# The turns of the attention output placed behind score units, and ahead of another tile's products

### Which function is being tuned?

```python
def attn_a(x):                       # B, S, D = 4, 512, 512; 32 heads of 16
    q, k, v = split(clip(x @ Wqkv.T, -8, 8), 3)
    q, k = layer_norm(q, q_w, q_b), layer_norm(k, k_w, k_b)
    scores = q @ k.T / sqrt(16) + slopes * (key_pos - query_pos)
    return (softmax(causal(scores)) @ v) @ Wout.T

def attn_b(x):                       # 32 heads of 16, no clip, no norm, no slopes
    q, k, v = x @ Wq.T + bq, x @ Wk.T + bk, x @ Wv.T + bv
    return (softmax(causal(q @ k.T / sqrt(16))) @ v) @ Wo.T + bo

def ffn(x):                          # 4-bit weights of width 1376 with a low-rank part
    return down(silu(gate(x)) * up(x))

x = x + attn_a(layernorm(x))
x = x + ffn(layernorm(x))
x = x + attn_b(layernorm(x))
x = x + ffn(layernorm(x))
```

### What was edited?

In steps 3 and 4 of a batch, the two turns of the attention output that stood behind the third score unit now stand behind the first and the second score unit, in TensorE's and in ScalarE's order; the products of the output weights stay behind the third. At the end of a phase, the turn of tile i + 1 is issued ahead of the products of tile i, where before two turns were followed by the products of two tiles. The list TURN_USES follows the new order.

```diff
--- before.py
+++ after.py
@@ -386,16 +386,21 @@
             def turn_uses():
                 uses = [("q1", 0, 0), ("k", 0, 0)]
                 for b, s in ALL_STEPS:
+                    sending = s in (3, 4) and b >= 1
                     if next_quad(b, s) is not None:
-                        uses += [("q1", b, next_quad(b, s)), ("k", b, next_quad(b, s))]
+                        uses.append(("q1", b, next_quad(b, s)))
+                    if sending:
+                        uses.append(("attn", b - 1, 2 * (s - 3)))
+                    if next_quad(b, s) is not None:
+                        uses.append(("k", b, next_quad(b, s)))
                     if maxed_quad(b, s) is not None:
                         uses.append(("q2", b, maxed_quad(b, s)))
+                    if sending:
+                        uses.append(("attn", b - 1, 2 * (s - 3) + 1))
                     if ending(b, s) is not None:
                         uses.append(("o",) + ending(b, s))
                     if 12 <= s < 16 and b < B:
                         uses.append(("norm", b + 1, s - 12))
-                    if s in (3, 4) and b >= 1:
-                        uses += [("attn", b - 1, 2 * (s - 3)), ("attn", b - 1, 2 * (s - 3) + 1)]
                     if s == STEPS - 1 and b + 1 < B:
                         uses += [("q1", b + 1, 0), ("k", b + 1, 0)]
                 return uses + [("attn", B - 1, i) for i in range(NT)]
@@ -659,13 +664,10 @@
                             t = pe.transpose(TURN_BANK[:, k * P:(k + 1) * P], attn[:, i, k * P:(k + 1) * P], ident[:])
                         t.then_inc(a_turned, 1)
 
-                    def output(b, m):
-                        turn_attn(b, 2 * m)
-                        turn_attn(b, 2 * m + 1)
-                        if b == 0 and m == 0:
+                    def output(b, tiles):
+                        if b == 0 and tiles[0] == 0:
                             pe.wait_ge(wo_in, 16)
-                        for half in range(2):
-                            i = 2 * m + half
+                        for i in tiles:
                             dst = take(("out", b, i))
                             pe.wait_ge(a_t_ready, b * NT + i + 1)
                             for k in range(NK):
@@ -685,6 +688,8 @@
                             values(*ending(b, s), (1, 2, 3))
                         masks(b, p, 0, turned, 1)
                         products(b, p, 0, turned)
+                        if sending:
+                            turn_attn(b - 1, 2 * (s - 3))
                         if projecting:
                             project(b + 1, 2 * (s - PAIRS) + 1)
                         masks(b, p, 1, turned, 0)
@@ -694,6 +699,8 @@
                             turn_q_with_max(b, maxed_quad(b, s))
                         masks(b, p, 1, turned, 1)
                         products(b, p, 1, turned)
+                        if sending:
+                            turn_attn(b - 1, 2 * (s - 3) + 1)
                         masks(b, p, 2, turned, 0)
                         if starting(b, s) is not None:
                             values(*starting(b, s), (0,))
@@ -704,8 +711,8 @@
                         if 12 <= s < 16 and b < B:
                             take_turn(("norm", b + 1, s - 12))
                             norm.turn(pe, Q0 + b + 1, s - 12, TURN_BANK)
-                        if s in (3, 4) and b >= 1:
-                            output(b - 1, s - 3)
+                        if sending:
+                            output(b - 1, (2 * (s - 3), 2 * (s - 3) + 1))
                         if s == STEPS - 1 and b + 1 < B:
                             project(b + 1, 4)
                             turn_q(b + 1, 0)
@@ -726,8 +733,11 @@
                     project(0, 5)
                     for b, s in ALL_STEPS:
                         step(b, s)
-                    for m in range(2):
-                        output(B - 1, m)
+                    turn_attn(B - 1, 0)
+                    for i in range(NT):
+                        if i + 1 < NT:
+                            turn_attn(B - 1, i + 1)
+                        output(B - 1, (i,))
 
                 @block.scalar
                 def _(act):
@@ -797,6 +808,8 @@
                             copy_values(*ending(b, s))
                         if turned is not None:
                             exps(*turned, 0)
+                        if sending:
+                            copy_attn(b - 1, 2 * (s - 3))
                         if projecting:
                             evacuate(b + 1, 2 * (s - PAIRS) + 1)
                         if next_quad(b, s) is not None:
@@ -805,12 +818,12 @@
                             copy_q_with_max(b, maxed_quad(b, s))
                         if turned is not None:
                             exps(*turned, 1)
+                        if sending:
+                            copy_attn(b - 1, 2 * (s - 3) + 1)
+                        if turned is not None:
                             exps(*turned, 2)
                         if 12 <= s < 16 and b < B:
                             norm.high(act, Q0 + b + 1, s - 12, TURN_BANK)
-                        if s in (3, 4) and b >= 1:
-                            copy_attn(b - 1, 2 * (s - 3))
-                            copy_attn(b - 1, 2 * (s - 3) + 1)
                         if s == STEPS - 1 and b + 1 < B:
                             evacuate(b + 1, 4)
                             copy_q(b + 1, 0)
```

### What did one profiled run look like?

The page is one execution under the profiler, slowest core; times in us unless marked ns, Lnnn a source line. Parts: engine busy times, 40 slices in busy tenths (PEclk is TensorE's granted clock), DMA queues, the critical chain, the costliest instruction groups (busy, mean ns, idle before and its releaser), DMA issues. The chain is left out here.

```text
span 2032.5 us, 31130 instructions
## 1 busy us (share of the span) xinstructions
PE 1905.3 (94%) x13121; PEld 1003.7 (49%) x13121; DVE 908.6 (45%) x1947; ACT 814.5 (40%) x1472; POOL 145.3 (7%) x157
## 2 busy tenths in 40 slices
PE   6999999999999999999989999999999998999998
PEld 3444444444444446555634444444444444566564
DVE  7763464455346254344316514624542462443332
ACT  3553364345435442222325543543543453322221
POOL 2000000000000031011030100100000000310000
PEclk9999999999999999999999999999999999999999
DMA  5000000000000242000010000000000012400000
GB/s 186 18 1 1 1 1 1 1 1 1 1 1 25 51 125 74 1 0 1 1 32 1 1 1 1 2 1 1 1 1 1 1 32 59 120 21 1 21 21 21
DMA packets 47099, 42.35 MB, mean 21 GB/s; under 512 B 14512, under 2 KB 35504, under 8 KB 46704
## 3 DMA queue, kind: packets, MB, share of 16 engines
q1 hardware_dynamic: 46960, 40.36, 6.7%
HBM read 35.31 MB, written 5.05 MB: 20 GB/s over the span
## 5 line engine op out<-in xcount | busy, mean ns | idle before, releaser
L899 DVE TENSOR_REDUCE qp<-banks 128x1 f32<-128x512 f32 (+3 forms) x1024 | 442.0, 485 | 454.9 <-PE banks L617 454.8
L774 ACT ACTIVATE probs<-banks 128x512 f32<-128x512 f32 (+1 forms) x768 | 362.2, 523 | 301.1 <-PE banks L625 300.9
L617 PE MATMUL banks<-k_t,scaled_out 31*128 31x512 f32 (+3 forms) x2048 | 388.5, 474 | 0.0
L625 PE MATMUL banks<-q,k_t 32*128 32x512 f32 (+3 forms) x2048 | 388.5, 474 | 0.0
L1295 PE MATMUL banks<-x_hi,gu 128*128 128x512 f16 (+1 forms) x704 | 268.5, 381 | 0.0
L1295 PE MATMUL banks<-x_lo,gu 128*128 128x512 f16 (+1 forms) x704 | 266.8, 379 | 0.0
L617 PEld LDWEIGHTS banks<-k_t,scaled_out 31*128 31x128 f32 x2048 | 169.1, 185 | 85.6 <-issue 30.8
L593 PE MATMUL banks<-tri,ident_b 128*128 128x128 bf16 (+1 forms) x768 | 186.4, 247 | 26.0 <-DVE qp L899 25.6
L593 PEld LDWEIGHTS banks<-tri,ident_b 128*128 128x128 bf16 x768 | 73.5, 97 | 270.6 <-issue 125.1
L601 PE MATMUL banks<-tri_t,ident_b 128*128 128x128 bf16 (+1 forms) x768 | 179.5, 240 | 0.3 <-ACT probs L774 0.3
L1463 DVE SCALAR_TENSOR_TENSOR hid<-banks,scale_gu,hid 128x512 f32<-128x512 f32 (+1 forms) x88 | 65.9, 749 | 249.1 <-PE banks L1301 243.9
(11 more groups left out here) (168 smaller groups left out, 2124.8 us busy)
## 6 DMA issues: line engine op xcount, KB each, us to landing
wide<-in_gate_q_t SPq DMA_DIRECT2D x20, 256.0 KB, 3.0
wide<-in_up_q_t SPq DMA_DIRECT2D x20, 256.0 KB, 3.4
wide<-in_down_q_t SPq DMA_DIRECT2D x20, 256.0 KB, 4.2
x<-in_Wqkv_t SPq DMA_DIRECT2D x4, 768.0 KB, 9.0
x<-in_x SPq DMA_DIRECT2D x1, 3072.0 KB, 12.9
out<-x SPq DMA_DIRECT2D x3, 1024.0 KB, 4.3
wide<-gate_up_b_parts SPq DMA_DIRECT2D x8, 352.0 KB, 6.0
x<-in_x SPq DMA_DIRECT2D x1, 1024.0 KB, 5.6
```

What stands on the lines that cost most here:

```text
L617: t = pe.matmul(dst[:, o:o + w], q1[r:r + ROWS_S, n % 2, i * P:(i + 1) * P], k_t[r:r + ROWS_S, n % 3, 0:w], start=False, stop=last, skip_g ...
L625: t = pe.matmul(dst[:, o:o + w], k_t[r:r + ROWS_T, n % 3, j * P:(j + 1) * P], q2[r:r + ROWS_T, n % 2, S - w:S], start=False, stop=last, sk ...
L774: act.activation(probs[:, (b * PAIRS + p) % 3, h, o:o + w], room(("T", b, head_unit(p, part, h)))[:, 0:w], ACT.Exp).then_inc(p_ready, 1)
L899: t = dve.tensor_reduce(qp[:, i, 2 * p + h, NEG_MAX:NEG_MAX + 1], src[:, o:o + w], AX.X, ALU.max, negate=True)
```

### How fast was the old version?

| | |
|---|---|
| median of three runs | 2036.32 us |
| the profiled execution | 2034.31 us, span 2032.5 us |
| TensorE matmul busy | 1905.3 us, 94% of the span |
| VectorE busy | 908.6 us, 45% |
| ScalarE busy | 814.5 us, 40% |
| mean granted TensorE clock | 0.989 |
| line 659, transposes of the attention output | 128 matmuls, median 273 ns |
| line 787, copy into o_t | 32 copies, 586 ns each |
| line 672, products of the output weights | 256 matmuls, median 592 ns |
| TensorE idle before line 659, until line 787 has copied | 25.4 us in 32 waits, over matmul and weight load together |

### What did the forecast say?

TensorE, busy 94% of the span, was taken to bound the kernel. Steps give 3 us and phase ends 1.6 us, about 4.6 us of 2036.3, less a little for ScalarE's queue: 2032.0 us, range 2028.0 to 2036.5.

### Did it help?

The edit hardly moved the run time (-0.30%).

The changed kernel takes 2030.18 us (median of 20 runs, 2025.22 to 2037.65); the kernel before takes 2036.53 us over as many (2029.77 to 2040.61). The ratio is 0.9970, with a 95% interval of 0.9962 to 0.9978: 6 us less. The profiled execution of the changed kernel happens to be its slowest, 2037.65 us with a span of 2035.9 us and a mean granted clock of 0.985, so the two spans must not be subtracted; the stretches that the change touches can be compared one by one.

A forecast was written before the change was run, and what follows sets the result against it.

The forecast's parts named there:

- The series at the step's end goes: End of steps 3 and 4: all 1.82 us from the last score products to the first product of Wo goes.
- Most of it is given back at the next turn: Inside steps 3 and 4: the k or q turn waits for ScalarE's copy, free at about 228.6, 1.8 us later.
- The sizes: Steps 3 and 4: next score unit some 1.57 us later; net gain 0.25 us a step, 12 steps: 3 us.
- The second turn is free: Before the last masks of a step: the second turn, 0.47 us, fits into TensorE's wait of 0.78 us.
- The phase end: End of each phase: wait between turns 2 and 3 (0.68 to 0.91 us) goes behind products; two phases, 1.6 us.
- The other side: Steps 3 and 4: ScalarE's copy and later second unit each cost 0.4 us; 2041 us; slower by over 0.2%: 0.09.

### Why was the prediction right?

**The main cause.** The change removes waits of TensorE, the engine that is busy 94% of the span: 1.82 us of turns and waits leave the end of each sending step, but most of it comes back as a new wait for the shared bank inside the step, and one wait of each phase end goes. A step that sends the attention output took 14.08 us from the addition of tile 0 to that of tile 2 and takes 13.80 us, twelve times; the end of an attention phase took 12.07 us from tile 0 to tile 3 and takes 11.18 us, twice. That is 12 x 0.27 + 2 x 0.89 = 5.0 us, and the 20 runs of each kernel show 6.35 us between their medians (2036.53 and 2030.18; the ratio's interval means 4.5 to 7.7 us). Read at the same mean clock, by a line through the times and mean granted clocks of all 88 runs of six kernels (1.10 us for each 0.001 of clock), the difference is 4.7 us, 0.8 either way. The forecast was 4.6 us by its sum and 2032.0 us as a time, 0.09% above the measured median and inside its range. The sum agrees with the 5.0 us of the traces and with the 4.7 us at one clock; of the other 1.6 us between the medians, the higher mean clock of the changed kernel's runs (0.0007) is 0.8 us, and the rest comes mostly from which runs of the kernel before are taken: 2036.53 us over 20, and 2035.85 over the 29 that the reading at one clock goes by.

**The series at the step's end goes: held.** It was said that 1.82 us of turns and waits ahead of the products of Wo would leave the end of the step. After the change those products start as the last score unit ends, 232.32 us against a last score product that ends at 232.38.

**Most of it is given back at the next turn: held, and it is the point of the case.** It was said that the k or q turn behind the first attention turn would have to wait until ScalarE had copied that one out of the shared bank, and that ScalarE would come to it only behind two exponentials. The profile after the change has exactly this: exponentials from 227.06 us on, the copy at 228.03 for 0.59 us, and the k turn at 228.67 with a new wait of 1.21 us before it. The Trainium skill, "TensorE: Matmul & The Clock Gate", section "Architectural detail: the array is 16× 32×32, not 1× 128×128", says that ScalarE takes its queue strictly in order; the trace agrees, since the four transposes took 0.66 us from 226.87 and the copy of them began only at 228.03. With the first turn moved behind the second unit and the second behind the third, the k turn waits for nothing, the step takes 12.74 us instead of 13.80, and the kernel 2010.88 us. So the changed order keeps 0.27 us of a step where 1.34 were to be had.

**The sizes: two small misses cancel.** The later score units were said to start 1.57 us later. They start 1.45 us later: the last masks at 231.45 us instead of 229.80, in a step whose first exponentials start at 227.06 instead of 226.86. ScalarE had emptied the bank 1.56 us after those exponentials began, where the forecast had counted 1.74 (the rows that it went by, 1.08 us of exponentials and 0.59 of copy, add up to 1.67). Against that, the sixteen products of Wo take 7.13 us instead of 7.03, which was not in the forecast; why they do is not shown. 1.82 - 1.45 - 0.10 = 0.27 us, so part of the closeness to the 0.25 us of the forecast is luck. The 1.06 us that the better order adds are the 1.45 less the 0.39 that one turn costs at the end of the step.

**The second turn is free: held.** It was priced at 0.47 us and said to fit into a wait of 0.78 us before the last masks. That wait is 0.30 us after the change. The last score unit starts 1.45 us later in its step, as it does with only this turn moved back behind the third unit, so the turn delays no score unit. Moved back, the step takes 14.20 us, 0.39 us more: the first product of Wo starts 0.49 us later in the step, near the 0.47 of the forecast, and the products take 7.03 us again instead of 7.13.

**The phase end: held.** 0.68 to 0.91 us was said for each; it is 0.89 us, with the first wait of 0.68 us still there.

**The other side did not come.** It was feared that ScalarE's copy ahead of the third pair of exponentials and the later start of the second unit would each cost another 0.4 us a step. ScalarE's second copy ended at 232.25 us, 0.20 us before the third pair of exponentials could start (232.45), and the second unit waited for nothing beyond the k turn. With steps of 13.80 us against 14.08 nothing of the feared 0.8 us is there.

**The clock, which the forecast had left out.** It said nothing of the clock. Single runs of the changed kernel lie between 2025.22 us (clock 0.993) and 2037.65 us (0.985), a spread twice the effect. Parts of the change measured alone came out in the wrong order: with the new order in the steps alone 2035.10 us at a mean clock of 0.9865, with the new order at the phase ends alone 2031.22 us at 0.9899, where the traces have 3.3 us for the steps and 1.8 for the ends. Read at one clock the two are -2.7 and -2.6 us. Whether the 0.0007 by which the changed kernel's mean clock lies above the kernel before is chance or is brought about by its other lengths is not settled: with a standard error of about 0.0004 on each mean it is within chance.

### What carries over to other kernels?

When several short jobs share one buffer, moving a job earlier moves the wait for its release onto whichever job uses the buffer next; look up in the new order who that is, and what the emptying engine has queued ahead of the copy. A better place for such a job is a wait of the bounding engine with no other user of the buffer close behind it: here one score unit later was worth five times as much per step (1.34 us against 0.27). And for effects below half a per cent, measure the distance between two fixed events in the trace beside the time, and look at the clock of every run before the parts are ranked by their medians.

### What did the runs show of the hardware?

The low clock comes in short stretches, mostly at one place of a batch. Windows of the kernel before (us, then busy us of TensorE's matmuls, of its weight loads, of VectorE, ScalarE and GpSimd, the granted clock, DMA share, GB/s), and the same of the changed one:

```profile
304.00:309.30 5.30, 3.51 (x39) 2.23 (x38) 3.58 (x10) 3.13 (x7) 0.00 (x0) 1.00 0.00 2
309.30:312.70 3.40, 3.37 (x15) 1.61 (x16) 0.00 (x0) 0.78 (x1) 0.00 (x0) 0.50 0.00 0
...
474.00:480.00 6.00, 5.04 (x53) 2.93 (x46) 4.06 (x11) 4.01 (x8) 0.00 (x0) 1.00 0.01 3
480.00:483.40 3.40, 2.53 (x20) 1.48 (x20) 1.37 (x3) 1.44 (x4) 0.00 (x0) 1.00 0.00 0
```

```profile
474.00:480.00 6.00, 4.17 (x43) 2.50 (x42) 4.08 (x11) 3.63 (x8) 0.00 (x0) 1.00 0.01 3
480.00:483.40 3.40, 3.40 (x16) 1.57 (x16) 0.31 (x1) 0.99 (x2) 0.00 (x0) 0.50 0.00 0
```

At 309.30 us TensorE is at 1.2 GHz for 3.4 us. It had just waited 1.30 us for VectorE's x_lo; its row in the timeline of the kernel before:

```profile
309.33 1.12 PE L567 MATMUL banks<-ident,qp 128*128 128x128 f32 x4 [1.30 <-DVE x_lo L178]
```

In the next batch of the kernel before the same place passes at 2.4 GHz, while the changed kernel falls there too. The first additions of the next two batches, again of the kernel before:

```profile
407.66 0.69 DVE L923 TENSOR_TENSOR x<-banks,x 128x512 f32<-128x512 f32 x1 [3.27 <-PE banks L672]
...
577.69 0.69 DVE L923 TENSOR_TENSOR x<-banks,x 128x512 f32<-128x512 f32 x1 [3.28 <-PE banks L672]
```

From the same addition in the batch before them, at 236.13 us, to the first of them it is 171.53 us, with such a stretch; from there to the second it is 170.03 us, without. One stretch costs 1.5 us, nearly a third of everything that this change brings. The Trainium skill, "TensorE: Matmul & The Clock Gate", section "Terms", puts the penalty at the throttled time times one minus the ratio of the clocks; that would be an estimate of 1.7 us for 3.4 us at half speed, and the measured 1.5 us is near it.

This price differs from that of the line through all 88 runs. A stretch takes 3.4 x 0.5 / 2030 = 0.0008 off the mean clock and costs 1.5 us, about 1.8 us for each 0.001, where the line gave 1.10. At 1.8, the means of the runs differ from the kernel before by an estimated -4.0 us for the steps alone, -1.5 for the ends alone, -4.2 for the whole change, -1.1 with only the second turn moved back behind the third unit, and -20.2 for the kernel whose turns stand one unit later. The traces say -3.3, -1.8, -5.0, -0.3 and -17.9, so about half of what the one-clock reading left over for the last of them (22.2 us against 17.9) is this price; the rest stays open.

In the profile of the kernel whose turns stand one unit later, the four distances between batches are 167.24 to 167.32 us and hold no such stretch. That is part of why it gained 25 us where its waits account for 18. In the profile of the changed kernel all four distances hold one such stretch (170.77 to 170.86 us); with the new order at the phase ends alone two of the four do (169.92 and 169.98 us without, 171.35 and 171.50 with). That the length of a batch decides how often these stretches come is an inference from one trace of each kernel, and was not tried by itself.
